# The order of the TensorE work inside one step of a windowed attention stage

**Profiler page.** How to read it: one execution, slowest core, us unless ns; L and a number is a source line. 1 busy time by engine, 2 the same in 40 slices (tenths; PEclk the granted TensorE clock), 3 DMA queues, 4 the chain that set the end, 5 groups by cost and what they waited for, 6 DMA issues and landing times.

```text
span 548.1 us, 10087 instructions; the slowest of 8 cores (543.1 to 548.1 us)
## 1 busy us (share of the span) xinstructions
PE 484.4 (88%) x3324; PEld 465.2 (85%) x3324; DVE 339.4 (62%) x923; ACT 312.3 (57%) x692; POOL 303.0 (55%) x406
## 2 busy tenths in 40 slices
PE   2488888888878776999999999999999999999991
PEld 1377777777777776999999999999999999999991
DVE  4769999999889674235365274374474845745324
ACT  1368889888789743454443543544545445455540
POOL 1988888888654202455365465554654646546451
PEclk9979999999999987999999999999999999999996
DMA  8253555554322412101011020020020200000000
GB/s 205 56 165 87 122 128 117 120 126 108 90 68 68 121 28 82 29 1 32 0 40 45 1 83 2 1 86 1 2 85 0 77 2 1 26 1 27 1 26 22
DMA packets 21012, 31.24 MB, mean 57 GB/s; under 512 B 2430, under 2 KB 11774, under 8 KB 20960
## 3 DMA queue, kind: packets, MB, share of 16 engines
q1 hardware_dynamic: 20960, 30.60, 20.9%
HBM read 16.48 MB, written 6.89 MB: 43 GB/s over the span
## 4 chain that ended last, share of the span: by engine, by line
PE 65%; DVE 19%; ACT 4%; issue 4%; DMA 3%; POOL 2%; SPq 1%; DVEq 0%; ACTq 0%; POOLq 0%
PE bank L572 26%; PE bank L585 26%; DVE conv L793 5%; DVE nscore L834 4%; PE bank L525 4%; PE bank L431 2%; PE bank L548 2%; ACT prob L684 2%; DVE x_in L858 1%; DVE k_all L816 1%; PE bank L465 1%; PE bank L551 1%; DMA wv<-in_wqkv 1%; DMA q_stack<-q_lo 1%; DVE bank L803 1%
## 5 line engine op out<-in xcount | busy, mean ns | idle before, releaser
L1051 POOL TENSOR_TENSOR k_room<-x_in,h_hi 128x392 fp32r<-128x392 f32 (+2 forms) x144 | 147.9, 1027 | 147.8 <-ACT x_in L722 143.1
L719 ACT ACTIVATE h_hi<-bank,vecs 128x392 fp32r<-128x392 f32 (+2 forms) x144 | 80.4, 559 | 164.8 <-PE bank L572 164.7
L572 PE MATMUL bank<-z_hi,w1h 128*128 128x392 f32 (+2 forms) x288 | 96.2, 334 | 3.5 <-DVE z_lo L937 3.5
L572 PE MATMUL bank<-z_lo,w1h 128*128 128x392 f32 (+2 forms) x288 | 94.6, 328 | 0.0
L572 PE MATMUL bank<-z_hi,w1l 128*128 128x392 f32 (+2 forms) x288 | 94.4, 328 | 0.0
L585 PE MATMUL bank<-h_hi,w2h 128*128 128x392 f32 (+2 forms) x288 | 93.7, 325 | 0.0
L585 PE MATMUL bank<-h_hi,w2l 128*128 128x392 f32 (+2 forms) x288 | 93.5, 325 | 0.0
L585 PE MATMUL bank<-k_room,w2h 128*128 128x392 f32 (+2 forms) x288 | 93.4, 324 | 0.0
L722 ACT ACTIVATE x_in<-bank,vecs 128x392 f32<-128x392 f32 (+2 forms) x144 | 79.3, 551 | 0.0
L495 PE MATMUL bank<-vt,probt 98*98 98x98 f32 x576 | 63.0, 253 | 0.0
L684 ACT ACTIVATE prob<-nscore,nmax 98x196 f32<-98x196 f32 x144 | 57.8, 452 | 6.9 <-DVE nmax L834 6.1
(11 more groups left out here) (106 smaller groups left out, 878.9 us busy)
## 6 DMA issues: line engine op xcount, KB each, us to landing
x_in<-in_xa SPq DMA_DIRECT2D x12, 294.0 KB, 5.2
k_room<-k_all SPq DMA_DIRECT2D x24, 147.0 KB, 2.5
relu_d<-relu SPq DMA_DIRECT2D x24, 147.0 KB, 3.6
proj_in<-relu_d SPq DMA_DIRECT2D x9, 392.0 KB, 3.8
q_stack<-q_hi SPq DMA_DIRECT2D x24, 98.0 KB, 2.0
y<-in_xr SPq DMA_DIRECT2D x4, 392.0 KB, 5.2
out<-r SPq DMA_DIRECT2D x4, 392.0 KB, 2.7
y<-in_xr SPq DMA_DIRECT2D x4, 336.0 KB, 3.6
```

What stands on the lines that cost most here:

```text
L572: mm = pe.matmul(hid[f % 2][:, 0:T], w[:, k, f * P:(f + 1) * P], x[:, k, :], start=n == 0, stop=n == 3 * KT - 1)
L719: act.activation(h_hi[:, b % HRING, 0:T], hid[f % 2][:, 0:T], ACT.Gelu, bias=col("b1", f)).then_inc(a_g, 1)
L1051: pool.tensor_tensor(h_lo[:, b % HRING, 0:T], h_f[b % 3][:, 0:T], h_hi[:, b % HRING, 0:T].bitcast(F32), ALU.subtract).then_inc(g_hl, 1)
```

**Starting point.**

| what | value |
|---|---|
| median of 3 runs | 550.05 us (549.72 to 562.29) |
| the profiled execution: its time, its span | 549.88 us, 548.1 us |
| busy: TensorE, VectorE, ScalarE, GpSimd | 88%, 62%, 57%, 55% of the span |
| busy in 120 to 140 us: TensorE, VectorE, ScalarE | 16.97, 18.92, 18.02 of 20 us |
| one turn, from one q product on the chain of waits to the next (112.04 to 126.30) | 14.26 us |
| granted TensorE clock, 60 to 180 us | 1.00 |
| granted TensorE clock, 180 to 200 and 200 to 220 us | 0.91, 0.83 |

**Task.**

```python
feat = chunks[0]
for i in range(NH):
    if i > 0:
        feat = feat + chunks[i]
    qkv = _conv1x1(feat, Wqkv[i], bqkv[i])
    q, k, v = jnp.split(qkv, [KEY_DIM, 2 * KEY_DIM], axis=1)
    q = depthwise_conv_5x5(q, Wdw[i]) + bdw[i]
    ...
    attn = softmax(jnp.einsum('bcn,bcm->bnm', q, k) * SCALE + bias[i])
    feat = jnp.einsum('bdm,bnm->bdn', v, attn).reshape(Bw, D, H, W)
    feats.append(feat)
src2 = _conv1x1(relu(jnp.concatenate(feats, axis=1)), Wproj, bproj)
x = layernorm(src + src2)
h = _conv1x1(gelu(_conv1x1(x, Wfc1, bfc1)), Wfc2, bfc2)
out = layernorm(x + h)
```

**Change tried.** Four calls of TensorE's step loop move from its end to its start. The loops of the other engines and all waits and buffers stay.

```diff
             for s in range(FIRST_STEP, LAST_STEP):
                 t, k = front_of(s)
+                if 0 <= s - TRANSPOSE_LAG < UNITS:
+                    transposes(s - TRANSPOSE_LAG)
+                if 0 <= s - ATTEND_LAG < UNITS:
+                    attend(s - ATTEND_LAG)
+                if ended(s - TURN_LAG):
+                    turn_back((s - TURN_LAG) // 2)
+                if s in LN0_STATS:
+                    stats(0, LN0_STATS.index(s), 1)
                 if 0 <= s + SCORES_LEAD < UNITS:
                     scores(s + SCORES_LEAD)
                 if t and k == Q_AT:
@@
                     v_product(t, V_AT.index(k))
                 if s == LN0_PROJ:
                     proj(0)
-                if 0 <= s - TRANSPOSE_LAG < UNITS:
-                    transposes(s - TRANSPOSE_LAG)
-                if 0 <= s - ATTEND_LAG < UNITS:
-                    attend(s - ATTEND_LAG)
-                if ended(s - TURN_LAG):
-                    turn_back((s - TURN_LAG) // 2)
-                if s in LN0_STATS:
-                    stats(0, LN0_STATS.index(s), 1)
```

**Estimate beforehand.** VectorE set the attention stage's pace, ScalarE close behind; a one-step loop would lengthen turns from 14.26 to 19.2 us. Eleven turns add 54 us, less 4 for DMA waits, feed-forward unchanged: 600 us, range 580 to 618.

**Outcome.** Run time went up by 15.7%.

The changed kernel takes 636.43 us (635.05 to 637.34, 4 runs) against 550.24 us; the ratio is 1.1569, 95% interval [1.1544, 1.1595]. It is slower by 86 us.

A forecast was written before the change was run, and what follows sets the result against it.

The forecast's parts named there:

- the ring: Attention stage: attention products, scores, front's product and ScalarE's copies form a loop inside one step, 3.7 us against 2.38.
- the length of a turn at full clock: Attention stage: a turn of six steps was to grow from 14.26 to 19.2 us, 4.9 more.
- The ring through ScalarE: Attention products wait for ScalarE's copy of probabilities; its next step waits for the product behind them: 3.7 us, eight-v-product step.
- the last thing but one: Place of the probabilities copy in ScalarE's step; attention products and copy were summed at six times 1.34 us a turn.
- Scores behind turning back: TensorE: turning back, now ahead of the scores, waits for VectorE's scaling; about 0.5 us a turn.
- The sum at full clock: Attention stage: pieces of a turn add to 19.2 us; eleven turns lose 54 us, less 4 for existing DMA waits.
- VectorE's wait ahead of its first tap: VectorE in the attention stage: this wait was to grow from 0.59 to about 1.4 us.
- a second risk: TensorE in the turns: a less busy engine may get a clock of 0.83 to 0.91, lengthening products; no time given.
- The rival outcome of the prediction: Moved work fills TensorE's 0.80 us gap ahead of scores, saving VectorE's 0.59 us per turn: about 543 us; over 2% faster, 0.02.

**Why the prediction missed the size.**

The prediction had the direction, the ring and the length of a turn at full clock right, and put the time at 600 us, range 580 to 618; it came to 636. What failed is its handling of TensorE's clock, and two smaller steps of its sum missed as well without moving the total.

**The main cause: in the attention stage the change closes a ring between TensorE and ScalarE inside one step. It makes a turn 19.2 us long instead of 14.26, and the idle time that it leaves on TensorE brings the granted clock down, which makes it up to 24.0 us.** About 52 of the 86 us are the longer turn at full clock and 34 us the clock.

- *The ring through ScalarE.* The prediction said that attention products wait for ScalarE's copy of the probabilities, that scores and the front's product stand behind them, and that ScalarE's next copy of probabilities stands behind the copy of that product. Runs cut it on either side: with the attention products alone put back in their old place the kernel took 584.12 us (ratio to the kernel before beside it 1.0586), and with TensorE's order kept but ScalarE's copy of the probabilities ahead of the front's copies 583.35 us (1.0573), against 1.1569 for the change. So about 10 of the 15.7 points hang on the ring, the lower clock that goes with it included.
- *The ReLU, missing from the sum.* In every second step the attention products wait for ScalarE's ReLU as well, which stands behind the copy. Of TensorE's 61.0 us of idle time ahead of these products, 33.3 us were ended by the ReLU. The prediction called the copy "the last thing but one" in ScalarE's step and gave the last thing no time and no wait. With the copy moved ahead and the ReLU left where it was, TensorE was still idle for 33.6 us there, 31.5 of them until the ReLU.
- *Scores behind turning back.* The prediction gave it about 0.5 us a turn and a wait for VectorE's scaling. In the changed kernel that wait is 0.3 us, once, from 60 to 200 us: turning back stands behind attention products that already waited, and by then the scaling is done (at 156.2 us, with turning back at 157.3). It comes up where the ring is cut on TensorE's side: 30.9 us in 25 waits with the attention products put back. With turning back moved alone, the kernel took 577.76 against 548.81 us, 29 us or 2.6 us in each of 11 turns (29 / 11); in the one turn that it had at full clock the price was 1.6 us (15.9 against 14.26). So the prices of the pieces do not add up, and the rest of 5.7 to 5.9 points in the two runs above is two different waits of about the same price.
- *Transposes.* Moved alone they cost nothing: ratio 1.0004.
- *The sum at full clock.* 19.2 us a turn was predicted. With filler, useless transposes of the identity that kept TensorE busy ahead of these waits and held the granted clock at 1.00, the changed kernel had 19.24 us a turn and took 604.6 us, ratio 1.0952, which is 52 us above 550. The prediction's sum was 54 us before it took off 4 for waits for DMA. That the two agree to 0.1 us is in part luck, as the ReLU was left out and some stretches of that turn hung on other engines: GpSimd's part of the convolution from 103.8 to 107.5 us, and VectorE from 113.1 to 115.5.
- *VectorE's wait ahead of its first tap* was to grow from 0.59 to about 1.4 us. It was 6.6 us in 7 waits, 0.9 on average, and with the filler 4.6 us in 8, as before: it grew only where the clock was low, and the ring alone did not lengthen it.
- *The clock, the step that failed.* The prediction took all products at their durations in the trace before, 0.49 to 1.16 us, and named a lower clock as "a second risk" with no term in the sum. With the change, the granted clock fell to 0.91 (40 to 100 us) and then to 0.66 to 0.77 (120 to 260 us), a turn took 24.0 us, and eight v products 1.91 us instead of 1.03. The filler, which adds work and takes none away, gave 34 us back (6.2 points of 550 us). The 604.6 us with filler stand inside the predicted range, the 636 us without it above. A warning was in the windows before: the clock was 0.85 from 20 to 40 us and 0.91 and 0.83 in the two windows from 180 to 220 us, where TensorE had waits (12.66, 14.81 and 15.12 busy microseconds of 20). A forecast that TensorE would fall from 17 to some 13 busy microseconds in 20 ought to have carried such a clock into its durations. Even 0.83 would have been too little: it lengthens the 10.6 us of TensorE's work in the predicted turn by 2.2 us, which over 11 turns is an estimated 24 us of the 34.

The granted clock of a stretch between these values is a mean over shorter stretches at two levels. In the kernel after:

```profile
68.50:71.70 3.20, 3.20 (x18) 3.16 (x18) 1.87 (x9) 0.38 (x2) 2.15 (x4) 0.50 0.10 36
86.00:95.00 9.00, 5.56 (x47) 4.56 (x45) 6.89 (x27) 5.62 (x15) 5.63 (x10) 1.00 0.31 83
```

The Trainium skill, page "TensorE: Matmul & The Clock Gate", section "What's actually happening", names these two levels: 2.4 GHz when busy, 1.2 GHz after idling. The trace agrees in the stretches at 1.00 and 0.50; with the attention products alone moved, the window from 100 to 120 us, at 0.51, is almost all at the lower level.

The rival outcome of the prediction, 543 us because the moved work fills TensorE's gap ahead of the scores, was tried by its cheapest part: the transposes alone in that gap took 549.37 against 548.81 us. In that kernel VectorE was busy for 19.02 of 20 us, as before, so filling a wait for it did not speed it up.

What stays open: how the 34 us of the clock divide over the waits was not measured, as filler was run with the whole change only; and no run moved the ReLU.

**What to carry to other kernels.**

In a software pipeline over several in-order engines, moving work earlier on one engine by less than a step can remove a whole step of slack. Before moving a piece ahead, list what it waits for, at which place of its own step the other engine produces that, and what the work now queued behind the piece feeds; if the list comes back to the same engine within one step, the ring's time is the new step time. Follow every wait of the moved piece and not only that for its data: here the wait for a buffer, freed by the ReLU at the very end of ScalarE's step, closed the same ring in every second step. When a cut takes back only a part, read from its trace which wait is left before calling the rest another cause. Add the clock to the sum: when TensorE's busy share falls, look up what clock the same trace grants in its idlest stretches, and price the matmuls at that as well; here the clock fell lower still, to 0.66.

**What the runs showed of the hardware.**

More work made the kernel faster: about 43 useless transposes in each of its turns, put where TensorE waited, took the changed kernel from a ratio of 1.1569 to 1.0952. The clock of the changed kernel steps down inside a turn:

```profile
64.29 0.93 PE L495 MATMUL bank<-vt,probt 98*98 98x98 f32 x8 [1.43 <-ACT probt L692]
...
68.24 1.53 PE L495 MATMUL bank<-vt,probt 98*98 98x98 f32 x8 [1.83 <-ACT relu L704]
...
70.22 1.82 PE L452 MATMUL bank<-wv,x_in 128*98 128x128 f32 x8
...
73.47 0.93 PE L495 MATMUL bank<-vt,probt 98*98 98x98 f32 x8 [1.09 <-ACT probt L692]
...
89.12 0.93 PE L495 MATMUL bank<-vt,probt 98*98 98x98 f32 x8 [1.83 <-ACT relu L704]
```

The same eight products take 0.93 us, then 1.53 us where the clock falls to 0.50 (68.5 to 71.7 us), and 0.93 us again one step later. It is not the single wait that decides: at 89.12 us the products stand behind the same 1.83 us of idle time, and the clock stays at 1.00 (86 to 95 us). The Trainium skill, page "TensorE: Matmul & The Clock Gate", section "HAM oscillation — how this bites in real kernels", tells of a kernel whose waits for DMA bring the lower clock back in every iteration. Here it is waits of the attention products for ScalarE, none over 1.9 us, and the clock of 0.66 to 0.77 over 140 us of this kernel is such a to and fro.

Two turns of the changed kernel, 20.6 and 24.0 us long:

```profile
82.20:102.80 20.60, 14.29 (x108) 12.43 (x107) 13.87 (x54) 12.42 (x32) 11.53 (x18) 0.92 0.35 87
148.90:172.90 24.00, 18.39 (x108) 16.55 (x107) 13.87 (x54) 12.42 (x32) 11.55 (x18) 0.71 0.27 73
```

The same 108 matmuls keep TensorE busy for 14.29 us in one and 18.39 us in the other, 4.1 us more, and the turn is 3.4 us longer. TensorE's idle time does not grow with it: it falls from 6.3 to 5.6 us (20.60 - 14.29; 24.00 - 18.39). The low clock also passes again. Core 0 in the same execution:

```profile
120.00:140.00 20.00, 16.22 (x94) 14.92 (x93) 10.46 (x43) 9.66 (x26) 8.18 (x13) 0.66 0.32 87
...
200.00:220.00 20.00, 13.50 (x101) 11.78 (x100) 13.62 (x55) 11.80 (x32) 7.84 (x14) 0.91 0.24 61
```

What makes a turn one of the long kind or of the short is not shown by these runs.
